# Second attention: counting router ranks in pieces of 512 columns, spread over the steps of the first and the last body

### What is the reference?

```python
# second attention: causal, window of 1024, 16 heads of 32
mask = (q_idx >= k_idx) & (q_idx - k_idx <= WINDOW)
scores = jnp.einsum('bhqd,bhkd->bhqk', q, k) / np.sqrt(HD)
attn = jax.nn.softmax(jnp.where(mask[None, None, :, :], scores, NEG), axis=-1)
out = jnp.einsum('bhqk,bhkd->bhqd', attn, v)
return jnp.einsum('bnh,hm->bnm', out, w_out)
...
# routed block: which tokens it takes
k = max(1, int(T * CAPACITY))                  # 256 of 2048
scores = jnp.einsum('btd,d->bt', hidden_states, w_router)
_, idx = jax.lax.top_k(scores, k)
idx = jnp.sort(idx, axis=-1)
```

### Which lines change?

The counts over 2048 scores are cut at every 512 columns and at the tile's own first column, so that a tile has four or five count instructions in place of one or two, each with a column of its own in `count` (now six wide). The count and the comparison with equal scores of the own tile are single items of a list; the list of eight tiles, 46 items, is dealt evenly over 64 steps of the first body (from the ninth) and over 56 steps of the last (from the third), at every step in place of once in 8 or 7. The remainders of the output weights are made in four parts of 512 columns within the seventh unit of the last body, in place of two parts of 1024 behind it.

```diff
--- before.py
+++ after.py
@@ -1780,7 +1780,7 @@
         ob = M.sb("ob", [P, 2, TB])
         dn = M.sb("dn", [P, 2 * H0 * TB // P])
         sr, junk, same = G.out_o1[:, :, :].rearrange("p g n -> p (g n)"), M.sb("junk", [P, 2, T], BF16), M.sb("same", [P, 2, P])
-        count, rank, sel = M.sb("count", [P, NT, 3]), M.sb("rank", [P, NT]), M.sb("sel", [P, NT], BF16)
+        count, rank_of, sel = M.sb("count", [P, NT, 6]), M.sb("rank", [P, NT]), M.sb("sel", [P, NT], BF16)
         place, numi, ordi = M.sb("place", [P, NT]), M.sb("numi", [P, NT], I32), M.sb("ordi", [P, SEL], I32)
         order, before = M.sb("order", [P, SEL]), M.sb("before", [P, P])
         onehot, number = junk[:, :, :].rearrange("p a (b n) -> p (a b) n", n=SEL), M.sb("number", [P, NT, 2], BF16)
@@ -2202,10 +2202,14 @@
 
             tokens = Chain(dve, se_link)
 
-            def ranks(t):
-
-                own = G.score[:, t:t + 1]
-                if t == 0:
+            def segments(t):
+                cuts = sorted({*range(0, T + 1, BANK), t * P})
+                return list(zip(cuts, cuts[1:]))
+
+            def rank(t, n):
+
+                own, pieces = G.score[:, t:t + 1], segments(t)
+                if t == 0 and n == 0:
                     dve.memset(count[:, :, :], 0.0)
                     dve.wait_ge(iota_done, 5)
                     dve.tensor_copy(number[:, :, 0], numi[:, :])
@@ -2213,17 +2217,24 @@
                     dve.tensor_copy(onesb[:, :], G.ones[:, :])
                     tokens.done(dve.tensor_copy(order[:, :], ordi[:, :]))
                     dve.wait_ge(sr_in, 16)
-                else:
-                    dve.tensor_scalar(junk[:, t % 2, 0:t * P], sr[:, 0:t * P], own, 0.0, ALU.is_ge, ALU.add,
-                                      accum_out=count[:, t, 0:1])
-                dve.tensor_scalar(junk[:, t % 2, t * P:T], sr[:, t * P:T], own, 0.0, ALU.is_gt, ALU.add,
-                                  accum_out=count[:, t, 1:2])
+                if n < len(pieces):
+                    k0, k1 = pieces[n]
+                    dve.tensor_scalar(junk[:, t % 2, k0:k1], sr[:, k0:k1], own, 0.0, ALU.is_ge if k1 <= t * P else ALU.is_gt,
+                                      ALU.add, accum_out=count[:, t, n:n + 1])
+                    return
                 tokens.done(dve.scalar_tensor_tensor(same[:, t % 2, :], sr[:, t * P:(t + 1) * P], own, before[:, :],
-                                                     ALU.is_equal, ALU.mult, accum_out=count[:, t, 2:3]))
+                                                     ALU.is_equal, ALU.mult, accum_out=count[:, t, n:n + 1]))
                 if t == NT - 1:
-                    tokens.done(dve.reduce_sum(rank[:, :], count[:, :, :], axis=AX))
-                    dve.tensor_scalar(sel[:, :], rank[:, :], float(SEL), None, ALU.is_lt).then_inc(sel_done, 1)
+                    tokens.done(dve.reduce_sum(rank_of[:, :], count[:, :, :], axis=AX))
+                    dve.tensor_scalar(sel[:, :], rank_of[:, :], float(SEL), None, ALU.is_lt).then_inc(sel_done, 1)
                     dve.wait_ge(sel_done, 1)
+
+            def ranked(position, tiles, first, steps):
+
+                todo = [(t, n) for t in tiles for n in range(len(segments(t)) + 1)]
+                upto = lambda p: min(len(todo), max(0, -(-len(todo) * (p - first + 1) // steps)))
+                for t, n in todo[upto(position - 1):upto(position)]:
+                    rank(t, n)
 
             def onehots():
 
@@ -2249,16 +2260,17 @@
                     for j in range(len(plans[u % NB].keys)):
                         for at in due(i, position(u, j), last) if j % 2 else ():
                             reduce(*at)
-                        if first and position(u, j) % 8 == 7 and position(u, j) // 8 < NT // 2:
-                            ranks(position(u, j) // 8)
-                        if last and position(u, j) % 7 == 5 and position(u, j) // 7 < NT // 2:
-                            ranks(NT // 2 + position(u, j) // 7)
+                        if first:
+                            ranked(position(u, j), range(0, NT // 2), 8, 2 * KEYS - 8)
+                        if last:
+                            ranked(position(u, j), range(NT // 2, NT), 2, 2 * KEYS - 16)
+                        if last and u == 2 * NB - 2 and j % 2 == 0 and j // 2 < NC:
+                            c = j // 2
+                            part = slice(c * D, (c + 1) * D)
+                            dve.wait_ge(w_hi, c // 2 + 1)
+                            dve.tensor_tensor(G.out_wl[:, part], wraw[:, c, :], raw(G.out_wh[:, part]), ALU.subtract
+                                              ).then_inc(w_lo, 1)
                     if last and u == 2 * NB - 2:
-                        for n in range(2):
-                            half = slice(n * 2 * D, (n + 1) * 2 * D)
-                            dve.wait_ge(w_hi, n + 1)
-                            dve.tensor_tensor(G.out_wl[:, half], wraw[:, 2 * n:2 * n + 2, :].rearrange("p c n -> p (c n)"),
-                                              raw(G.out_wh[:, half]), ALU.subtract).then_inc(w_lo, 1)
                         dve.wait_ge(den_in, 16)
                         dve.reciprocal(dn[:, :], dn[:, :]).then_inc(rden, 1)
                     if last and u == 2 * NB - 1:
```

### Where does the old version spend its time?

The page is one execution under the profiler, slowest core; times in us unless marked ns, Lnnn a source line. Parts: engine busy times, 40 slices in busy tenths (PEclk is TensorE's granted clock), DMA queues, the critical chain, the costliest instruction groups (busy, mean ns, idle before and its releaser), DMA issues. The chain is left out here.

```text
span 1579.0 us, 23584 instructions
## 1 busy us (share of the span) xinstructions
PE 1489.7 (94%) x7013; PEld 1071.0 (68%) x7013; DVE 1034.5 (66%) x2829; ACT 759.9 (48%) x1295; POOL 508.8 (32%) x723
## 2 busy tenths in 40 slices
PE   6999999999999999999998999999999988999998
PEld 4778788888766887788754545555555545787776
DVE  5553666666566658877766876666667864668582
ACT  5623665565575424433334545555555543125561
POOL 0000677777622335222211211222222223044052
PEclk9999999999999999999969999999999998999999
DMA  5002212122100434467794404324224115845021
GB/s 181 1 1 87 75 73 110 73 90 96 41 14 14 145 97 130 137 188 206 205 270 177 114 8 118 68 59 117 48 76 117 34 37 154 284 144 183 4 104 14
DMA packets 107126, 161.55 MB, mean 102 GB/s; under 512 B 12353, under 2 KB 63697, under 8 KB 100625
## 3 DMA queue, kind: packets, MB, share of 16 engines
q1 hardware_dynamic: 101868, 153.64, 32.3%
q10 hardware_dynamic: 4516, 5.38, 1.0%
q0 software_dynamic: 640, 1.31, 0.4%
HBM read 117.44 MB, written 42.87 MB: 102 GB/s over the span
## 5 line engine op out<-in xcount | busy, mean ns | idle before, releaser
L2111 ACT ACTIVATE l_pt<-banks 128x1024 f32<-128x1024 f32 (+3 forms) x288 | 218.6, 811 | 162.1 <-PE banks L1986 160.1
L2183 DVE CUSTOM_DVE_ANT_0 stage<-banks,l_edges 128x384 f32<-128x384 f32 (+3 forms) x384 | 201.5, 542 | 100.3 <-issue 99.4
L2023 PE MATMUL banks<-l_pt,l_v 128*64 128x512 f32 (+3 forms) x1152 | 230.0, 521 | 3.2 <-POOL l_pt L2081 3.2
L724 POOL TENSOR_TENSOR ex_hl<-ex_h,ex_hh 128x512 fp32r<-128x512 f32 x128 | 165.6, 1301 | 81.0 <-ACT ex_hh L692 80.8
L2080 POOL TENSOR_TENSOR l_turn<-l_before 128x2 f32<-128x2 f32 x192 | 39.8, 207 | 411.4 <-ACT l_pt L2111 400.6
L2186 DVE TENSOR_REDUCE l_mx<-banks 128x1 f32<-128x384 f32 (+1 forms) x208 | 113.1, 544 | 49.0 <-PE banks L1964 48.2
L757 DVE SCALAR_TENSOR_TENSOR ex_rw<-banks,ex_wb 128x512 f32<-128x512 f32 x128 | 88.3, 691 | 79.1 <-PE banks L75 79.0
L2023 PEld LDWEIGHTS banks<-l_pt,l_v 128*64 128x64 f32 x1152 | 70.9, 141 | 96.6 <-issue 71.5
L692 ACT ACTIVATE ex_hh<-ex_h 128x512 fp32r<-128x512 f32 x128 | 80.9, 632 | 103.6 <-DVE ex_h L765 102.3
L73 PE MATMUL banks<-ex_xlh,ex_wh 128*128 128x512 f32 x256 | 101.6, 397 | 2.1 <-DVE ex_rw L757 2.1
L1964 PE MATMUL banks<-k,q 96*128 96x384 f32 (+3 forms) x296 | 93.5, 407 | 8.9 <-DVE l_mx L2183 3.7
(11 more groups left out here) (455 smaller groups left out, 3515.9 us busy)
## 6 DMA issues: line engine op xcount, KB each, us to landing
ex_wb<-gates_by_expert SPq DMA_DIRECT2D x16, 1024.0 KB, 4.7
l_v<-layer_v SPq DMA_DIRECT2D x8, 1024.0 KB, 17.2
layer_qk<-qkv_yh SPq DMA_DIRECT2D x30, 256.0 KB, 3.2
layer_qk<-qkv_yl SPq DMA_DIRECT2D x30, 256.0 KB, 3.6
layer_v<-qkv_vs SPq DMA_DIRECT2D x15, 512.0 KB, 4.8
ex_ws<-ew_in SPq DMA_DIRECT2D x16, 384.0 KB, 5.0
l_q<-layer_qk SPq DMA_DIRECT2D x12, 512.0 KB, 7.8
l_k<-layer_qk SPq DMA_DIRECT2D x12, 512.0 KB, 14.0
```

The lines of the kernel that those rows point to most:

```text
L724: pool.tensor_tensor(hl[:, k % RING, :], h[:, k % RING, :], raw(hh[:, k % RING, :]), ALU.subtract).then_inc(hl_done, 1)
L2023: last = pe.matmul(bank[h * 2 * HD:(h + 1) * 2 * HD, (qa - b * BT) * P:(qz + 1 - b * BT) * P], v[par][:, kt, h, :], pt[:, step_part(b, j), ...
L2111: act.activation(pt[:, step_part(b, j), :, 0:width], G.banks[:, 2 * slot:2 * slot + 2, 0:width], ACT.Exp, scale=scale).then_inc(p_done, 1)
L2183: dve.tensor_tensor_reduce(cutoff[:, n % 4, 0:width], G.ps[5 + n % MB][:, 0:width], masked, 1.0, NEG, ALU.add, ALU.max, mx[:, h, m, c:c + ...
```

### How fast was the old version?

| | |
|---|---|
| median of 3 runs | 1581.12 us (1576.73 to 1583.57) |
| profiled execution, its own time | 1580.7 us |
| profiled execution, span | 1579.0 us |
| TensorE (PE) busy | 1489.7 us, 94% |
| TensorE weight load (PEld) busy | 1071.0 us, 68% |
| VectorE (DVE) busy | 1034.5 us, 66% |
| ScalarE (ACT) busy | 759.9 us, 48% |
| GpSimd (POOL) busy | 508.8 us, 32% |
| second attention, first exponential to the end of the last | about 797 to 1321 us of the span |

### What happened to the run time?

The kernel now needs 1.7% less time.

The changed kernel takes 1553.87 us (median of 6 runs, 1551.61 to 1558.83) against 1581.42 us for the kernel before beside it: a ratio of 0.9831, 95% interval 0.9811 to 0.9851, faster by about 27 us (1.7%). The profiled execution took 1555.15 us, its span is 1553.4 us.

The account below looks back on a forecast made before the run. The prediction took TensorE to set the pace in the second attention, with 9.9 us more idle in the outer bodies, partly VectorE's doing; 60% of it won, 6 us, gave 1581 - 6 = 1575 us, range 1568 to 1584.

Parts of the forecast that it names:

- That TensorE sets the pace and waits for VectorE in the outer bodies: Second attention: TensorE busy 236.14 of 240 us in the middle bodies; in the outer ones its matmuls wait for VectorE's reductions.
- The sum of idle time: First and last bodies: TensorE idle beyond the middle bodies' rate by about 6.6 + 3.3 = 9.9 us.
- The share won, 60%: Outer bodies: 60% of the 9.9 us won, 6 us, since some waits come from the load itself.
- The way to the other side, VectorE near 90% busy turning pieces into waits: Last body: 6.4 us of extra pieces become TensorE waits, first body wins nothing; about 1588 us; chance of slower 0.12.
- The cost of a piece: Counts in the outer bodies: 0.29 us for each piece more, 45 more, 13 us of VectorE, off the path.
- The weights' remainders matter little: Output weights' remainders: two of 1.22 us become four of about 0.7, which matters little.

### Why the prediction had the direction right and the size wrong

The change made the kernel faster by 27 us, from 1581.42 to 1553.87; 6 us had been forecast, with 1568 us as the lower end of the range. The direction was held loosely: the largest of the chances, 0.48, stood on a change within 0.5%.

**Main cause.** VectorE runs in order, and the count of ranks for one tile held it for 2.6 to 3.0 us in one stretch, while the reductions that free TensorE's three banks stood behind it. TensorE ran out of banks, waited up to 2.4 us at a time, and after some of these waits worked for some us at half its clock. Dealt out as pieces of at most 512 columns (0.74 us), no more than two in a row (1.4 us), the same counts cost nearly nothing. The second attention runs in four bodies of 8 units, and only the first and the last, the outer ones, have counts; the proof is in the two middle ones: with the long counts put in there too they went from 240.9 to 280.7 us, with the same counts in pieces to 243.2, though VectorE then does even more work (202.7 us against 197.6).

**That TensorE sets the pace and waits for VectorE in the outer bodies: right.** In the first body the waits for reductions (lines 2183 and 2186) fell from 9.2 us to 0.6, in the last from 5.3 to none that the view lists: this is 13.9 of the 14.5 us by which TensorE's idle time fell.

**The sum of idle time: too small, by what its windows left out.** The prediction took 9.9 us of TensorE's idle time beyond the middle bodies' rate as VectorE's doing, from 840 to 960 and 1200 to 1280 us. Over all units of the outer bodies the idle time is 11.0 + 10.7 us, where the middle bodies' rate would give 4.2, an excess of 17.5 us. Most of what was missing is in the second unit of the first body, 20.6 us long before and 15.2 after, and in the seventh of the last, 26.7 and 20.3, whose end was past 1280. The eighth was left out too, but its idle time did not change (1.9 us before, 2.1 after). The rows give start and end, length, busy time and instructions of TensorE, weight load, VectorE, ScalarE and GpSimd, then the granted clock:

```profile
819.50:840.12 20.62, 18.18 (x73) 10.60 (x74) 12.48 (x54) 8.13 (x11) 2.76 (x10) 0.80 1.01 411
...
1278.82:1305.50 26.68, 22.40 (x89) 10.52 (x87) 15.49 (x52) 10.94 (x16) 6.40 (x16) 0.81 0.03 8
```

After the change:

```profile
821.59:836.79 15.20, 14.72 (x73) 8.71 (x74) 12.59 (x58) 8.13 (x11) 2.76 (x10) 0.98 1.01 406
...
1261.59:1281.85 20.26, 18.34 (x90) 9.02 (x88) 14.31 (x56) 10.74 (x17) 4.42 (x16) 1.00 0.04 11
```

**The share won, 60%: too low.** The prediction took 60% of the excess as won, since some waits would come from VectorE's load. 14.5 of the 17.5 us went, 83%. The pieces add work to VectorE, but no waits.

**The clock: the step that was missing.** The prediction put it at nothing and gave no reason. The rows above show what it was worth: the same 73 matmuls at a mean clock of 0.80 before and 0.98 after, the work of the seventh unit at 0.81 and 1.00. A row that reads "busy" at half the clock hides time as surely as an idle one. Unit by unit the lower clock cost 15.0 us of the outer bodies before and 1.1 after, so its gain is nearly as large as that of the idle time. With the long counts in the middle bodies it came along with the waits, from 1.7 us to 17.2. The Trainium skill, "TensorE: Matmul & The Clock Gate", Part 1, says that "the default state is throttled, and activity releases the throttle"; the trace agrees: after a wait of 1.17 us for a bank (ended at 1281.03 us) the granted clock stood at 0.50 (1.2 GHz) from 1282 to 1284 us, and rose again from 1284 to 1286 (0.71) with TensorE busy without a gap. Idle time and clock together, 14.5 + 13.9, make the outer bodies' gain of 29.7 us but for 1.3; 2.1 us went back in the middle ones, 1.8 of it as clock, where nothing was changed.

Not all of the clock's 13.9 us can be laid to the counts. In the kernel before, the clock was already at 0.50 when the first of these units began, and this cost 2.5 us before the count instructions started (829.64 us); after the change it cost 0.3. And 3.6 us were lost from 1298 to 1306 us, behind a wait of 1.32 us for GpSimd's select, not for a bank:

```profile
819.50:829.33 9.83, 9.83 (x35) 5.39 (x35) 5.80 (x32) 4.26 (x5) 1.10 (x4) 0.75 1.00 402
1298.00:1306.00 8.00, 7.68 (x30) 4.31 (x31) 0.86 (x1) 3.18 (x5) 3.02 (x11) 0.55 0.00 0
```

Nor does a fall follow every wait. In one middle unit TensorE was idle for 1.2 us before and 1.3 after, and only after at a mean clock of 0.92:

```profile
1031.41:1051.87 20.46, 19.26 (x104) 11.05 (x102) 12.37 (x67) 10.75 (x17) 4.41 (x16) 1.00 0.14 52
```

```profile
1016.35:1038.53 22.18, 20.88 (x104) 11.29 (x102) 12.37 (x67) 10.74 (x17) 4.41 (x16) 0.92 0.13 48
```

Unchanged code differs too: the last body with its long counts lost 7.5 us by the clock in the kernel before and 3.4 us, at like idle time (10.7 and 11.0), where long counts were added to the middle bodies. So some 4 us of the total are chance of this kind, and which wait is followed by a lower clock stays open.

**The way to the other side, VectorE near 90% busy turning pieces into waits: did not come.** Over the whole last body VectorE is busy for 82% (97.08 of 117.75 us). In the third and fourth units of the last body VectorE is busy for 90% after the change (35.92 of 40.13 us), and TensorE idle for 0.2:

```profile
1200.63:1240.76 40.13, 39.92 (x208) 22.25 (x206) 35.92 (x162) 22.44 (x34) 8.90 (x32) 1.00 0.07 25
```

**The cost of a piece: its duration right, its price twice too high, and harmless when spread.** The pieces took 0.741 us for 512 columns, where 0.21 + 512 x 1.04 ns gives 0.74. The prediction charged 0.29 us for each of 45 pieces more, 13 us of VectorE; VectorE is busy for 6.4 us more in the whole kernel (1034.5 and 1040.9), since the read of the accumulator runs beside the next instruction (both start at 1279.63 us in the kernel before) and an instruction starts a little ahead of the end of the one in front (1279.63 against 1277.63 + 2.07). With all pieces of a tile back to back the kernel took 1589.01 us, 0.5% more than before: there the fixed cost lengthens the stretch. With long instructions but only one of them at a time it took 1566.31. So the gain needs both parts, short pieces and reductions between them, and the times follow the length of the stretch for which counts hold VectorE: stretches of 3.0 to 3.3 us gave 1589 us, of 2.6 to 3.0 gave 1581, of up to 2.35 gave 1566 and of up to 1.4 gave 1554.

**The weights' remainders matter little: right.** Moved alone they gave 1580.56 us, a ratio of 0.9992 (0.9973 to 1.0011); with the counts alone changed, 0.983 (0.9798 to 0.9861).

### What carries over to other kernels?

Work that is off the critical path but on the engine that frees the critical engine's buffers is judged by its longest stretch, not by that engine's busy share: deal it out in short pieces, with the tasks that free the buffers between them. What counts is the length of the whole stretch and not the number of pieces in it: here two in a row, 1.4 us, cost nothing that can be seen, while blocks of 2.6 us and more did, and single instructions of up to 2.35 us kept about half of the cost. Where below 2.35 us the cost begins was not measured. When TensorE's waits are priced, read the granted clock beside the idle time, unit by unit and over the whole stage, and cut both traces at the same instruction instead of at round times.

### What was unexpected of the hardware?

In these traces the lowered clock cost about three quarters of the waits that came with it: eight long counts in each middle body, 43 us of VectorE's work in all, added 20.3 us of idle time to TensorE and 15.5 us by the clock.

GpSimd's select takes 0.41 us and the small product ahead of it 0.20 almost everywhere (up to 0.86 and 0.64 at the end of the last unit); beside VectorE's two subtractions of 128x1024 with both inputs in SBUF they took 1.40 and 1.19 us before, and 1.39 and 0.84 with the counts alone changed. The Trainium skill, "SBUF — State Buffer", under "SBUF: two separate sides", has a VectorE instruction with two SBUF inputs and a GpSimd instruction that reads SBUF lock each other out for a whole instruction; these durations agree. It didn't show in the kernel's time (0.9992 for the move alone).
